# Block transposes on VectorE around the division of an attention layer, group statistics by shuffles, the division's product on GpSimd, and new orders on all engines

## What was changed

The per-channel moments of `bn_stats` are joined across the 4 or 8 channels of a group by shuffles of partitions on VectorE, so that `bn_aggr` gives the group's mean and variance at once; `gm1`, `gm2`, GpSimd's `mean_square` and VectorE's `variance` go. Both sets of heads of `pv` write halves of one bank. VectorE turns that bank in blocks of 32x32 (`turned`), takes the reciprocal, GpSimd multiplies (`on_out`), and VectorE turns the product back (`back`); `oc`, `ot` and `ont` go. The residual `x2t` is copied by ScalarE on its own (`x2c`, half the size of `onc`). The calls in the lists of all engines, and the banks, are ordered anew.

```diff
-            def mean_square(i, layer, *marks):
-                gp.tensor_scalar(m[:, 1:2], m[:, 0:1], m[:, 0:1], m[:, 1:2], ALU.mult, ALU.add).then_inc(s[f"ms{layer}"], 1)
-            def gm1(i, *marks):
-                mm(bank[home["o0", i]][:, TOK:TOK + 2], w("mean1"), mv[0](i), start=True, stop=True).then_inc(s["gm1"], 1)
-            def gm2(i, *marks):
-                mm(bank[home["o1", i]][:, TOK:TOK + 2], w("mean2"), mv[1](i), start=True, stop=True).then_inc(s["gm2"], 1)
+            def on_out(i, *marks):                            # on GpSimd
+                after(marks)
+                pool.wait_ge(s["oinv"], i + 1)
+                gp.tensor_tensor(on(i), oB(i)[:, :, :, 0:HD].rearrange("p g b d -> p b g d"),
+                                oinv(i).rearrange("p g b -> p b g").unsqueeze(3).to_broadcast((P, BLOCKS, SETS, HD)), ALU.mult
+                                ).then_inc(s["on"], 1)
...
-            def pv(i, g, b, *marks):
-                freed(*marks)
-                home["pv", g, i] = b
+            def pv(i, g, *marks):
+                marks = list(marks)
+                if g == 0:
+                    home["pv", i] = marks.pop(0)
+                freed(*marks)
+                b = home["pv", i]
...
-                        last = mm(bank[b][32 * j:32 * j + 32, 0:TOK], vaug_all[:, i % SLOTS, m, QUADS * g + j, :],
+                        last = mm(bank[b][32 * j:32 * j + 32, g * TOK:(g + 1) * TOK], vaug_all[:, i % SLOTS, m, SETS * j + g, :],
...
-            def ot(i, b, *marks):
-                for u in range(TILES):
-                    for g in range(SETS):
-                        last = tr(bank[b][:, (2 * u + g) * P:(2 * u + g + 1) * P], oT[g](i)[:, u * P:(u + 1) * P], ident)
-            def ont(i, *marks):
-                for u in range(TILES):
-                    last = tr(bank[home["x2t", i]][:, u * P:(u + 1) * P], on(i)[:, u].rearrange("p h d -> p (h d)"), ident)
...
-            def oc(i, g, *marks):
-                copy(oT[g](i), bank[home["pv", g, i]][:, 0:TOK]).then_inc(s["oT" + "EO"[g]], 1)
-            def onc(i, *marks):
-                copy(onT(i), bank[home["x2t", i]][:, :]).then_inc(s["onT"], 1)
+            def x2c(i, *marks):
+                after(marks)
+                act.wait_ge(s["x2T"], i + 1)
+                copy(x3(i).rearrange("p u c -> p (u c)"), bank[home["x2t", i]][:, 0:TOK]).then_inc(s["x2c"], 1)
...
+            def join(i, layer, n):
+                b = bn[layer - 1](i)
+                return v.stream_shuffle(b[:, 6 * n:12 * n], b[:, 0:6 * n], [r ^ n for r in range(32)])
+            def sh1(i, layer, *marks):
+                dve.wait_ge(s[f"bn{layer}"], i + 1)
+                join(i, layer, 1).then_inc(s[f"twos{layer}"], 1)
...
             def mean(i, layer, *marks):
                 after(marks)
-                dve.wait_ge(s[f"bn{layer}"], i + 1)
+                dve.wait_ge(s["fours1" if layer == 1 else "eights2"], i + 1)
                 v.bn_aggr(mv[layer - 1](i), bn[layer - 1](i)).then_inc(s[f"mv{layer}"], 1)
-            def variance(i, layer, *marks):
-                v.tensor_scalar(nvar[layer - 1](i), g[:, 0:1], g[:, 0:1], g[:, 1:2], ALU.mult, ALU.subtract
-                                ).then_inc(s[f"nvar{layer}"], 1)
...
             def variance_eps(i, layer, *marks):
-                v.scalar_tensor_tensor(out=vare[layer - 1](i), in0=nvar[layer - 1](i), scalar=0.0, in1=col(f"eps{layer}"),
-                                       op0=ALU.min, op1=ALU.subtract, reverse1=True).then_inc(s[f"vare{layer}"], 1)
+                v.tensor_scalar(vare[k](i), mv[k](i)[:, 1:2], (EPS1, EPS2)[k], None, ALU.add).then_inc(s[f"vare{layer}"], 1)
...
+            def turned(i, *marks):
+                dve.wait_ge(s["pvE"], i + 1)
+                dve.wait_ge(s["pvO"], i + 1)
+                v.transpose(oB(i).rearrange("p g b r -> p (g b r)"), bank[home["pv", i]][:, :]).then_inc(s["oB"], 1)
             def oinv_out(i, *marks):
-                v.reciprocal(oinv(i), bank[home["ot", i]][:, :].rearrange("p (u h d) -> p u h d", u=TILES, h=HEADS)[:, :, :, HD]
+                v.reciprocal(oinv(i), oB(i)[:, :, :, HD]).then_inc(s["oinv"], 1)
-            def on_out(i, *marks):
-                v.tensor_tensor(on(i), bank[home["ot", i]][:, :].rearrange(
-                    "p (u h d) -> p u h d", u=TILES, h=HEADS)[:, :, :, 0:HD],
-                    oinv(i).unsqueeze(3).to_broadcast((P, TILES, HEADS, HD)), ALU.mult).then_inc(s["on"], 1)
+            def back(i, *marks):
+                dve.wait_ge(s["on"], i + 1)
+                v.transpose(onT(i), on(i).rearrange("p b g d -> p (b g d)")).then_inc(s["onT"], 1)
...
```

More of the change, by code:

```diff
@@ L26 @@
 EPS1, EPS2 = 1e-6, 1e-5
-GROUP1, GROUP2 = C // 32, C // 16
+GROUPS_OF = (C // 32, C // 16)
 SLOTS = 3
@@ L95, in table @@
     heads = t["L2_conv_w_qkv"].reshape(C, HEADS, 3, HD)
-    order = [SETS * j + g for g in range(SETS) for j in range(QUADS)]
     at("w2_q")[:] = heads[:, :, 0].reshape(C, C)
     at("w2_k")[:] = heads[:, :, 1].reshape(C, C)
-    at("w2_v")[:] = heads[:, order, 2].reshape(C, C)
-    at("w2_o")[:] = t["L2_conv_w_out"].reshape(HEADS, HD, C)[order].reshape(C, C)
+    at("w2_v")[:] = heads[:, :, 2].reshape(C, C)
+    at("w2_o")[:] = t["L2_conv_w_out"]
     for k in range(2):
@@ L117, in table @@
     columns["in_half0"][0:32], columns["in_half1"][32:64] = 1.0, 1.0
-    columns["eps1"], columns["eps2"] = np.full(P, EPS1, np.float32), np.full(P, EPS2, np.float32)
     for k in range(2):
@@ L182, in build @@
         gw_all = sb("gw_all", [P, SLOTS, TILES, C])
[L185 to L188, removed]
+        bn = [ring(f"bn{k}", [P, 6 * GROUPS_OF[k - 1]]) for k in (1, 2)]
+        mv, vare, rstd = ([ring(f"{n}{k}", [P, w]) for k in (1, 2)] for n, w in (("mv", 2), ("vare", 1), ("rstd", 1)))
         xn = [ring(f"xn{k}", [P, TOK]) for k in (1, 2)]
@@ L207, in build @@
         pT = [ring(f"pT{g}", [P, QUADS, TILES, TOK], 2) for g in range(SETS)]
[L208 to L212, removed]
+        BLOCKS = TOK // 32
+        oB = ring("oB", [P, SETS, BLOCKS, 32])
+        oinv = ring("oinv", [P, SETS, BLOCKS])
+        on = ring("on", [P, BLOCKS, SETS, HD])
+        onT = ring("onT", [P, TOK])
         x3 = ring("x3", [P, TILES, C], IMAGES)
@@ L399, in _ @@
[L399 to L408, removed]
@@ new lines, in _ @@
+            inverse_deviation(3, 1); phi_out(7); inverse_deviation(0, 2); score_shift(2); inverse_deviation(4, 1)
+            score_shift(3); x2b_out(0); inverse_deviation(1, 2); x2b_out(1); inverse_deviation(2, 2); score_shift(4)
+            x2b_out(2); inverse_deviation(5, 1); inverse_deviation(6, 1); score_shift(5); inverse_deviation(3, 2)
+            on_out(0); score_shift(6); wrap(0); inverse_deviation(7, 1); z_difference(0); z_sum(0); on_out(1)
+            inverse_deviation(4, 2); score_shift(7); x2b_out(3); wrap(1); inverse_deviation(5, 2); z_sum(1)
@@ L412, in _ @@
+            on_out(2); z_difference(1); x2b_out(4); x2b_out(5); inverse_deviation(6, 2); on_out(3); wrap(2)
+            inverse_deviation(7, 2); z_sum(2); x2b_out(6); on_out(4); z_difference(2); wrap(3); z_difference(3)
+            z_sum(3); x2b_out(7); wrap(4); z_sum(4); z_difference(4); on_out(5); on_out(6); on_out(7); wrap(5)
+            z_difference(5); z_sum(5); wrap(6); z_sum(6); z_difference(6); wrap(7); z_sum(7); z_difference(7)
         @block.tensor
@@ L582, in x2t @@
                 for u in range(TILES):
-                    last = tr(bank[b][:, TOK + u * P:TOK + (u + 1) * P], x2b(i)[:, u * P:(u + 1) * P], ident)
+                    last = tr(bank[b][:, u * P:(u + 1) * P], x2b(i)[:, u * P:(u + 1) * P], ident)
                 last.then_inc(s["x2T"], 1)
-            def gm2(i, *marks):
[L588 to L591, removed]
-                mm(bank[home["o1", i]][:, TOK:TOK + 2], w("mean2"), mv[1](i), start=True, stop=True).then_inc(s["gm2"], 1)
             def qk2(i, b, *marks):
@@ L741, in _ @@
             pe.wait_ge(s["zeros"], 1)
[L742 to L746, removed]
@@ new lines, in _ @@
+            o0(2, 4, ("x1", 2)); v1m(0, 2, ("theta", 6)); s1(0, 1); s0(5, 4, ("x1", 3)); fold_mlp(2, 0, ("v1", 1))
+            p0t(3, 7, ("b2_rd", 1)); proj0(7, 5, ("p0", 5)); qk1(1, 3); o0(3, 7); v1m(1, 6); gwm(4, 0, ("c_rd", 1))
+            s1(1, 1); p1t(0, 6, ("v1", 2)); gwm(5, 7, ("x1", 4)); qk1(2, 0, ("gw", 5)); p0t(4, 4, ("p0", 6))
+            s0(6, 2); o1(0, 6); gwm(6, 0, ("q1", 3)); fold_out2(4, ("p0T", 5)); s1(2, 3); v1m(2, 1, ("p1", 2))
+            gwm(7, 6, ("x2", 1)); o0(4, 5, ("theta", 8)); p1t(1, 2, ("p0", 7)); qk1(3, 1, ("v1", 3))
@@ new lines, in _ @@
+            v1m(3, 7, ("gw", 6)); o1(1, 2); qk2(0, 5); p0t(5, 7, ("v1", 4)); s1(3, 4); sm(0, 0, 0, 2, ("x2", 2))
+            p1t(2, 6, ("gw", 8)); v1m(4, 5, ("qkO", 1)); v2m(0, 7); o1(2, 6); p0t(6, 0, ("nmaxE", 1)); qk1(4, 1)
+            x2t(0, 7, ("vaug", 1)); s0(7, 0, ("p0T", 7)); sm(0, 1, 2, 4, ("v1", 5), ("nmaxE", 2))
```

(129 more changed lines are left out.)

147 lines of the change are left out of this document (23 added, 124 removed).

## The computation

```python
def group_norm(x, groups, eps):                  # L1: 32 groups of 4 channels, L2: 16 groups of 8
    xg = x.reshape(B, H, W, groups, C // groups)
    mean = jnp.mean(xg, axis=(1, 2, 4), keepdims=True)
    var = jnp.var(xg, axis=(1, 2, 4), keepdims=True)
    return ((xg - mean) * jax.lax.rsqrt(var + eps)).reshape(B, H, W, C) * scale + bias

x = L0(x)                                        # attention over pooled keys, added to x
x = x + attention(group_norm(x, 32, 1e-6))       # L1: one head of 128 channels
# L2: 8 heads of 16 channels
qkv = jnp.einsum('bhwc,cd->bhwd', group_norm(x, 16, 1e-5), w_qkv)
scores = softmax(einsum('bcq,bck->bqk', q, k) * 16 ** -0.5)
o = einsum('bqk,bck->bqc', scores, v)            # heads side by side: (B, H, W, C)
x = x + einsum('bhwc,cd->bhwd', o, w_out) + b_out
x = x + L3(x)                                    # Hartley transform, block MLP, transform back
```

## Where the time went without the edit

| | before |
|---|---|
| time, median of 3 runs (lowest to highest) | 154.07 us (153.34 to 155.71) |
| the profiled execution: its own time, its span | 154.05 us, 152.3 us |
| TensorE (PE) busy, share of the span, instructions | 146.1 us, 96%, 1405 |
| VectorE (DVE) busy | 104.0 us, 68%, 265 |
| ScalarE (ACT) busy | 109.1 us, 72%, 261 |
| GpSimd (POOL) busy | 51.7 us, 34%, 115 |
| the chain that ended last | PE 87%, DMA 4%, DVE 2%, ACT 2% |
| VectorE `variance` (L1095), 128x1 from PSUM, x16 | 4.5 us, 282 ns each |
| GpSimd `x2b_out` (L319), 128x256, x8 | 7.5 us, 942 ns each |
| ScalarE `oc` (L913), 128x256, x16; `onc` (L919), 128x512, x8 | 5.8 us; 4.7 us |

### Profiler output for the unedited kernel

The page is one execution under the profiler, slowest core; times in us unless marked ns, Lnnn a source line. Parts: engine busy times, 40 slices in busy tenths (PEclk is TensorE's granted clock), DMA queues, the critical chain, the costliest instruction groups (busy, mean ns, idle before and its releaser), DMA issues.

```text
span 152.3 us, 3718 instructions
## 1 busy us (share of the span) xinstructions
PE 146.1 (96%) x1405; PEld 114.5 (75%) x1405; DVE 104.0 (68%) x265; ACT 109.1 (72%) x261; POOL 51.7 (34%) x115
## 2 busy tenths in 40 slices
PE   7989999999999999999999999999999999999992
PEld 4679989877778679767766668767677657799991
DVE  0569999999996797648996279549876213255643
ACT  3589889764779756984688854796278896768870
POOL 6566984673344411622231031350200000725100
PEclk9999999999999999999999999999999999999999
DMA  5960000000000000000000000000000010000013
GB/s 148 336 273 4 9 0 0 0 2 4 2 2 4 0 2 6 0 0 2 6 4 4 4 0 0 9 0 4 4 0 4 8 40 0 34 4 34 0 37 136
DMA packets 2800, 4.30 MB, mean 28 GB/s; under 512 B 352, under 2 KB 2272, under 8 KB 2784
## 3 DMA queue, kind: packets, MB, share of 16 engines
q1 hardware_dynamic: 2496, 3.87, 7.3%
q10 hardware_dynamic: 288, 0.21, 0.4%
HBM read 2.90 MB, written 1.05 MB: 26 GB/s over the span
## 4 chain that ended last, share of the span: by engine, by line
PE 87%; DMA 4%; DVE 2%; ACT 2%; SPq 1%; issue 1%; POOL 1%; DVEq 0%
PE psum L647 11%; PE psum L658 10%; PE psum L626 9%; PE psum L553 5%; PE psum L573 5%; DMA tab<-in_weights 4%; PE psum L602 3%; PE psum L699 3%; PE psum L544 3%; PE psum L518 2%; PE psum L685 2%; PE psum L728 2%; PE psum L535 2%; PE psum L563 2%; PE psum L669 2%; PE psum L720 2%
## 5 line engine op out<-in xcount | busy, mean ns | idle before, releaser
L1148 DVE TENSOR_REDUCE nmax<-psum 128x4 f32<-128x1024 f32 x32 | 38.1, 1215 | 8.9 <-PE psum L626 8.8
L907 ACT ACTIVATE pT<-psum 128x1024 f32<-128x1024 f32 x32 | 31.4, 1026 | 3.6 <-PE psum L647 3.5
L647 PE MATMUL psum<-qk 32*128 32x256 f32 (+1 forms) x256 | 18.3, 400 | 0.1
L626 PE MATMUL psum<-qk 16*128 16x256 f32 (+1 forms) x256 | 18.1, 396 | 0.3 <-issue 0.3
L658 PE MATMUL psum<-pT,vaug_all 128*32 128x256 f32 x256 | 15.7, 382 | 0.0
L383 POOL TENSOR_SCALAR mv<-mv 128x1 f32<-128x1 f32 x16 | 6.2, 386 | 27.2 <-DVE mv L1088 27.0
L327 POOL TENSOR_TENSOR rstd<-vare,half 128x1 f32<-128x1 f32 x16 | 10.8, 678 | 12.3 <-DVE vare L1101 12.3
L626 PEld LDWEIGHTS psum<-qk 16*128 16x128 f32 (+1 forms) x256 | 11.8, 184 | 4.2 <-ACT pT L907 1.0
L647 PEld LDWEIGHTS psum<-qk 32*128 32x128 f32 (+1 forms) x256 | 11.6, 184 | 4.4 <-issue 1.5
L333 POOL COPY zE<-zE 128x17 f32<-128x17 f32 x8 | 1.6, 200 | 38.4 <-ACT zE L924 38.4
L658 PEld LDWEIGHTS psum<-pT,vaug_all 128*32 128x32 f32 x256 | 7.4, 109 | 6.2 <-issue 1.7
(11 more groups left out here) (160 smaller groups left out, 353.9 us busy)
## 6 DMA issues: line engine op xcount, KB each, us to landing
out<-x SPq DMA_DIRECT2D x8, 128.0 KB, 1.9
tab<-in_weights SPq DMA_DIRECT2D x1, 708.0 KB, 8.6
tab<-in_weights SPq DMA_DIRECT2D x1, 576.0 KB, 6.2
x0T<-in_xT SPq DMA_DIRECT2D x4, 128.0 KB, 3.1
x0T<-in_xT_rest SPq DMA_DIRECT2D x1, 512.0 KB, 7.0
tab<-in_weights SPq DMA_DIRECT2D x1, 320.0 KB, 7.4
qk<-stage_all SPq DMA_DIRECT2D x16, 8.0 KB
tab<-in_weights ACTq DMA_DIRECT2D x1, 128.0 KB, 2.9
```

Source lines behind the costliest of these rows:

```text
L626: last = mm(bank[(b0, b1)[j // 2] + j % 2][:, u * TOK:(u + 1) * TOK], at[:, u, 0, :], at[:, :, 1, :], start=True, stop=True)
L647: last = mm(bank[(b0, b1)[j // 2] + j % 2][:, m * TOK:(m + 1) * TOK], at[:, m, 1, :], at[:, :, 0, :], start=True, stop=True)
L907: go(pT[g](i)[:, 2 * k:2 * k + 2].rearrange("p j m t -> p j (m t)"), pair(home["st", g, i][k]), ACT.Exp).then_inc(s["exp" + "EO"[g]], 1)
L1148: v.tensor_reduce(nmax2(i)[:, g, 2 * k:2 * k + 2, :], pair(home["sm", g, i][k]).rearrange("p j (u m) -> p j u m", u=TILES), AX.X, ALU.max, ...
```

## Forecast, written ahead of the run

TensorE was taken as the bound, busy 146.1 of 152.3 us. Taking 13.2 us off gave a span of 139.1 and a time of 140.9 us; with 4 us given back as waits, 145 us, between 139 and 151.

## Timing with the edit

Faster: a run takes 6.0% less time than it did.

| | before | after |
|---|---|---|
| time, median | 153.99 us (4 runs) | 144.59 us (4 runs) |
| ratio after to before | | 0.940, 95% interval 0.936 to 0.944 |
| last exponential of L2 starts at | 129.6 us | 124.9 us |
| last output projection `o2` starts at | 138.3 us | 130.0 us |
| span of the profiled execution | 152.3 us | 144.0 us |

The kernel became 6% faster, by 9.4 us. The trace read here is of a further execution of the same kernel; it took 145.88 us, 1.3 more than the median.

A forecast was written before the change was run, and what follows sets the result against it.

The forecast's parts named there:

- TensorE's 13.2 us: Busy time of four groups leaving TensorE: heads' output turns 4.8 us, turns back 3.1, small group-mean matmuls 2.7 and 2.6.
- The 4 us given back as waits for VectorE: Allowance of 4 us for TensorE waiting where turns or products queue behind 1.2 us reductions in VectorE's full early list.
- VectorE's prices: VectorE's added calls: eight turns 5.4 us, eight turns back 3.4, 40 shuffles 7.1; net of removed work, 8.0 us more.
- the forecast's way to the other side: VectorE sets the pace: its 8.0 us on the path, half of TensorE's gain idle, about 156 us; slower: chance 0.07.
- The division's way: Two VectorE passes with GpSimd between would delay `o2` and the last layer for every image; part of the 156 us case.

## Review

### Why the prediction was right, and which of its terms were not

The kernel took 144.59 us where 145 was forecast, faster as forecast. The main cause is the one named: TensorE sets the pace, and turns and small matmuls left it. With that work given back to the changed kernel, unread, it took 152.34 us, so 7.7 of the 9.4 us won came back; by the distance from each start to the next, what was put back holds TensorE for 7.8 us, and what the change took off held it for 9.2. That the number came out so closely is luck: two terms were off by about 4 us each, in opposite directions. And a condition that the forecast did not mention was met.

**TensorE's 13.2 us, "nearly all of it on the path": right in kind, too large.** The sum took the groups' busy time. A 128x128 turn lasts 275 ns, but the next one starts 0.11 us later, and the end of each group runs under the instruction behind it. Taken from each start to the next over the whole trace before, the turns held TensorE for 3.7 us, the turns back for 2.2 and the small matmuls for 3.4: 9.2 us. Work of this kind, put back once, cost 7.7 us of time and held TensorE for 7.8 by starts; put back a second time it cost 8.8 and held it for 8.8. The step that failed is reading a group's busy time as the time that its removal frees.

The Trainium skill, page "TensorE: Matmul & The Clock Gate", section "Part 4: PE-mode transpose", gives about 275 ns for a 128x128 transpose in bf16 within a kernel, most of it access latency (modelled at 173 ns). The duration agrees with this trace, 275 ns in f32. By the page's figures about 0.10 us, an estimate, would be left if the latency of one ran under the next; the trace shows 0.11 us from start to start.

**The 4 us given back as waits for VectorE: not there.** Without the 40 shuffles, and with the short aggregate, the changed kernel took 144.52 us, the same, and only 0.2 us of TensorE's waits in the changed kernel name VectorE's turn. VectorE's prices themselves were good: 705 ns for the turn against 681, 435 against 422 for the turn back, 158 to 178 against 178 for a shuffle; GpSimd's product took 643 ns against 942. But they too were durations. With other work between them a shuffle held VectorE for 0.07 to 0.09 us at the places read; all 40 held it for 4.4 us by starts rather than 7.1. The aggregates, which now read 24 or 48 elements in place of 6 and which the forecast left out, held it for 2.1 us more. VectorE's busy time rose by 4.8 us in place of 8.0. Taking 9.2 and 0 for 13.2 and 4 gives 144.8 us, the same forecast for better reasons.

**The orders: left out, and decisive.** The forecast took the gain from the operations and let the new orders count for nothing. The same operations in the old orders, the new calls standing where the old ones stood or where their input is ready, took 158.61 us: 4.8 us slower than before, 14 slower than in the new orders. TensorE there idled for 14.9 us of the span against 7.0 and was busy for 4.9 us more with the same instructions, and VectorE had 33% of the chain against 4%. That is near the forecast's way to the other side, VectorE setting the pace, for which it gave 156 us. But the path was another: the waits that name VectorE's turn, 3.6 us, were those of the next scores for a bank that the turn had yet to read, and the last exponential started 5.0 us later than before, while from there to the last output projection `o2` it took 8.3 us against 8.7. So TensorE's relief is the source of the gain, and in the one arrangement of the old orders that was run none of it arrived. Which of the moves in the new orders matter was not taken apart.

**The division's way** was feared to delay the last layer. From the last exponential to the last output projection it shrank from 8.7 to 5.1 us; with TensorE's work given back it was 7.0. TensorE has no idle time in this stretch in any of the three kernels, so its length is the work that TensorE's list holds there. Before, it held 1.6 us (by starts) of the turns that go, and 32 of the matmuls that apply the scores to the values; now it holds 16 of these and no such turns:

```profile
126.08 1.07 PE L635 MATMUL psum<-pT,vaug_all 128*32 128x256 f32 x16
127.08 0.71 PE L644 MATMUL psum<-tab,onT 128*128 128x128 f32 x4
```

So the shorter stretch shows less work and another order, not a faster division. That ScalarE's two copies and two hand-overs are gone was not run alone. Of the gain, 1.7 us did not come back with TensorE's work, and 1.4 of these are the difference between the 9.2 us taken off and the 7.8 put back; about 0.3 us, within the noise, is left for anything else.

### What to carry to other kernels

Price work that leaves a pipelined engine by the distance from its start to the next instruction's start, at the place where it stands, and not by duration or by its group's busy time: here that was 9.2 us instead of 13.2. An engine with free time took work for nothing here only where its list was arranged for it: dependent shuffles cost less with other work between them (155.82 us in place of 158.11 in the old orders), and a bank's new reader that stood behind other work made the scores wait (3.6 us). When operations and orders change together, put the old load back into the new orders and the new operations into the old ones; neither alone shows what carries the gain.

### What the runs showed of the hardware

In the changed kernel VectorE starts an independent instruction before the last one has ended: 0.07 us after the start of a shuffle that lasts 0.16. One that needs the shuffle's result, and waits for a semaphore that the shuffle sets, started 0.20 to 0.21 us after it. A chain of three shuffles and an aggregate held the engine from 27.50 to 28.41 us where nothing stood between. The Trainium skill, page "VectorE: DVE Perf Modes", section "The DRAIN you can't avoid", says that the next instruction doesn't start until the pipe is empty, and then: "A next op that is not held starts earlier". The traces here agree with the second sentence: 0.07 us against a duration of 0.16. The section also measured a chain of copies in which a semaphore after each cost nothing; here the wait for the result cost 0.13 us a shuffle, and for these short instructions the measurement decides.
